# A third buffer for the decoder's normalised rows, written two units ahead

**Profile.** How to read it: one execution, slowest core, us unless ns; L and a number is a source line. 1 busy time by engine, 2 the same in 40 slices (tenths; PEclk the granted TensorE clock), 3 DMA queues, 4 the chain that set the end, 5 groups by cost and what they waited for, 6 DMA issues and landing times. The chain is left out here.

```text
span 751.6 us, 15058 instructions
## 1 busy us (share of the span) xinstructions
PE 678.8 (90%) x4697; PEld 560.6 (75%) x4697; DVE 481.2 (64%) x1877; ACT 336.2 (45%) x958; POOL 217.5 (29%) x384
## 2 busy tenths in 40 slices
PE   2969999999898989879999999978898798999997
PEld 2757677777676767658888888857666587888886
DVE  3566666666666666555767776678753787576765
ACT  2646666666666656533323332256633222223221
POOL 4344444343434343500202013014444333000000
PEclk9999999999999999999999999989999799999999
DMA  8114000000000000000000001020000000000000
GB/s 227 14 32 131 16 7 21 0 21 0 21 0 21 0 15 1 16 1 1 29 2 14 14 14 29 1 57 0 2 1 1 0 1 1 15 1 14 0 16 15
DMA packets 17468, 14.49 MB, mean 19 GB/s; under 512 B 1624, under 2 KB 14480, under 8 KB 17424
## 3 DMA queue, kind: packets, MB, share of 16 engines
q1 hardware_dynamic: 14880, 12.62, 6.2%
q10 hardware_dynamic: 2544, 1.31, 0.6%
HBM read 12.88 MB, written 1.05 MB: 19 GB/s over the span
## 5 line engine op out<-in xcount | busy, mean ns | idle before, releaser
L427 ACT ACTIVATE ARENA<-ARENA,NEGM 128x128 f32<-128x128 f32 (+1 forms) x256 | 114.0, 447 | 99.4 <-DVE NEGM L516 99.4
L558 POOL TENSOR_SCALAR ARENA<-ARENA,RCP 128x128 f32<-128x128 f32 (+1 forms) x256 | 106.7, 437 | 172.1 <-DVE RCP L538 172.1
L848 PEld LDWEIGHTS bank<-W2S,ARENA 128*128 128x128 f32 x1024 | 123.3, 192 | 4.8
L848 PE MATMUL bank<-W2S,ARENA 128*128 128x128 f32 x1024 | 125.0, 276 | 0.0
L802 DVE SCALAR_TENSOR_TENSOR ARENA<-bank,WSL,ARENA 128x128 f32<-128x128 f32 x240 | 67.5, 344 | 50.0 <-PE bank L848 49.8
L833 PE MATMUL bank<-XTHI,SPLITS 128*128 128x512 f32 (+1 forms) x256 | 91.4, 419 | 7.5 <-DVE ARENA L750 7.5
L906 ACT ACTIVATE ARENA<-bank,COLS 128x512 f32<-128x512 f32 x64 | 44.0, 688 | 95.2 <-PE bank L833 94.9
L906 ACT ACTIVATE ARENA<-bank 128x512 f32<-128x512 f32 x64 | 38.3, 599 | 106.3 <-PE bank L833 105.9
L516 DVE CUSTOM_DVE_ANT_0 ARENA<-bank,MB 128x128 f32<-128x128 f32 (+1 forms) x256 | 75.6, 350 | 14.0 <-PE bank L265 13.7
L290 PE MATMUL bank<-ARENA 128*64 128x256 f32 (+1 forms) x512 | 55.7, 337 | 15.6 <-DVE ARENA L434 13.6
L244 PEld LDWEIGHTS bank<-SPLITS 128*128 128x128 f32 x384 | 49.9, 190 | 26.4 <-issue 25.7
(11 more groups left out here) (177 smaller groups left out, 1224.6 us busy)
## 6 DMA issues: line engine op xcount, KB each, us to landing
W1RAW<-in_L_ffn_W SPq DMA_DIRECT2D x8, 256.0 KB, 2.6
CS<-in_ctx SPq DMA_DIRECT2D x8, 128.0 KB, 2.2
X<-in_x ACTq DMA_DIRECT2D x4, 256.0 KB, 10.6
W1RAW<-in_L_ffn_w_gate SPq DMA_DIRECT2D x8, 128.0 KB, 2.1
W1RAW<-in_L_ffn_w_up SPq DMA_DIRECT2D x8, 128.0 KB, 2.2
out_x<-X SPq DMA_DIRECT2D x4, 256.0 KB, 2.3
RAW<-in_L_xattn_Wq SPq DMA_DIRECT2D x2, 256.0 KB, 6.4
RAW<-in_L_xattn_Wk SPq DMA_DIRECT2D x2, 256.0 KB, 7.8
```

Of the source, the lines that this page charges most:

```text
L427: act.activation(SP[k][:, c:c + w], SP[k][:, c:c + w], ACT.Exp, bias=NEGM[k][:, i:i + 1], scale=-1.0, accum_out=RSUM[k][:, i:i + 1]).then_ ...
L558: last = pool.tensor_scalar(SP[k][:, c:c + w], SP[k][:, c:c + w], RCP[k][:, i:i + 1], 1.0, ALU.mult, ALU.mult)
L848: l = pe.matmul(P[4 + e % 2][:, t * D:(t + 1) * D], HT[e % 2][:, j, t * T:(t + 1) * T], W2S[m][:, (2 * e + j) * D:(2 * e + j + 1) * D], st ...
```

**Old kernel.**

| what | value |
| --- | --- |
| time, median of 3 runs | 753.46 us (751.68 to 753.91) |
| the profiled execution, its own time | 753.68 us |
| its span in the profile | 751.6 us |
| TensorE busy | 678.8 us, 90% |
| VectorE busy | 481.2 us, 64% |
| ScalarE busy | 336.2 us, 45% |
| GpSimd busy | 217.5 us, 29% |
| TensorE's mean granted clock | 0.984 of full speed |

**Task.**

```python
sa = attention(y, y, y, causal=True)
y = layernorm(y + sa, g1, beta1)
ca = attention(y, Z, Z, causal=False)
y = layernorm(y + ca, g2, beta2)
h = jax.nn.relu(jnp.einsum('bsd,df->bsf', y, w1) + b1)
ff = jnp.einsum('bsf,fd->bsd', h, w2) + b2
y = layernorm(y + ff, g3, beta3)
```

**Patch.** The rows of unit n go into one of three buffers, the third of which is the first mixture's `W2S[0]`, whose weights are not needed any more. VectorE writes the rows of unit 1 ahead of the loop. In the turn of unit n it then writes the rows of unit n+2, after the copy of the probabilities, where before it wrote those of unit n+1 ahead of that copy. The wait for a free buffer is one residual older. Everything else is the same; the places that read the rows take them from the new buffer.

```diff
--- before.py
+++ after.py
@@ -933,6 +933,10 @@
 
             return a[:, (n % 2) * width:(n % 2 + 1) * width]
 
+        def rows_of(n):
+
+            return (YS[:, 0:U * N], YS[:, U * N:2 * U * N], W2S[0][:, 0:U * N])[n % 3]
+
         def hidden(n, m):
 
             return buf(UPT if m < 2 else UP, n, U * 512)[:, (m % 2) * W:(m % 2 + 1) * W]
@@ -964,10 +968,10 @@
             stage, k = n // UNITS, n % UNITS
             src, group = ((X, G_MIX), (YR, G_SELF), (YR, G_CROSS))[stage]
             dve.wait_ge(s("rstd_ready"), group + k + 1)
-            at_least(dve, s("dres_done"), n - 1)
+            at_least(dve, s("dres_done"), n - 2)
             for t in range(U * QB):
                 tile = k * U * QB + t
-                l = dve.tensor_scalar(buf(YS, n, U * N)[:, t * D:(t + 1) * D], src[:, tile * D:(tile + 1) * D],
+                l = dve.tensor_scalar(rows_of(n)[:, t * D:(t + 1) * D], src[:, tile * D:(tile + 1) * D],
                                       MV[:, tile, 0:1], RSTD[:, tile:tile + 1], ALU.subtract, ALU.mult)
                 if t % QB == QB - 1:
                     l.then_inc(s("dy_ready"), 1)
@@ -976,7 +980,7 @@
 
             stage = n // UNITS
             done = 2 * (n - UNITS)
-            y = buf(YS, n, U * N).rearrange("p (t d) -> p t d", d=D)
+            y = rows_of(n).rearrange("p (t d) -> p t d", d=D)
             full = [128, U * QB, D]
             pool.wait_ge(s("dyt_ready"), U * (n + 1))
             pool.tensor_tensor(y, y, BC[:, 2 * stage - 1, :].unsqueeze(1).to_broadcast(full), ALU.mult
@@ -1017,7 +1021,7 @@
                     t = v * QB + q
                     tok = slice((k * U * QB + t) * D, (k * U * QB + t + 1) * D)
                     l = dve.scalar_tensor_tensor(out=YR[:, tok], in0=s_bank(n, v)[:, q * D:(q + 1) * D],
-                                                 scalar=URCP[:, c + t:c + t + 1], in1=buf(YS, n, U * N)[:, t * D:(t + 1) * D],
+                                                 scalar=URCP[:, c + t:c + t + 1], in1=rows_of(n)[:, t * D:(t + 1) * D],
                                                  op0=ALU.mult, op1=ALU.add)
             l.then_inc(s("dres_done"), 1)
 
@@ -1026,7 +1030,7 @@
             k = n % UNITS
             dve.wait_ge(s("dav_ready"), U * 2 * UNITS + n - 2 * UNITS + 1)
             dve.wait_ge(s("dgb_done"), 2 * (n - UNITS + 1))
-            dve.tensor_tensor(YR[:, k * W:(k + 1) * W], t_bank(n, 0)[:, :], buf(YS, n, U * N), ALU.add
+            dve.tensor_tensor(YR[:, k * W:(k + 1) * W], t_bank(n, 0)[:, :], rows_of(n), ALU.add
                               ).then_inc(s("dres_done"), 1)
 
         def dve_unit_stats(dve, n):
@@ -1063,6 +1067,7 @@
             dve.tensor_scalar(BC[:, 6, :], BC[:, 6, :], GATE[:, 1:2], None, ALU.mult)
             dve.tensor_tensor(BC[:, 4, :], BC[:, 4, :], BC[:, 7, :], ALU.add).then_inc(s("dconst"), 1)
             dve.wait_ge(s("dconst"), 1)
+            dve_unit_normalised(dve, 1)
             for n in range(LAST_UNIT + 1):
                 if n < 2 * UNITS:
                     dve_unit_max(dve, n)
@@ -1072,10 +1077,10 @@
                     dve_final_stats(dve, 0)
                     dve_unit_stats(dve, n - 1)
                     dve_next_normalised(dve, 1, 0, G_DEC[0] + 1)
-                else:
-                    dve_unit_normalised(dve, n + 1)
                 if n < 2 * UNITS:
                     unit_probs(dve, dve.tensor_copy, n, 1)
+                if n + 2 <= LAST_UNIT:
+                    dve_unit_normalised(dve, n + 2)
                 if 1 <= n < LAST_UNIT:
                     dve_unit_stats(dve, n - 1)
                 if n == 2 * UNITS + 2:
@@ -1094,7 +1099,7 @@
                 pe.wait_ge(s("dy_ready"), U * n + v + 1)
                 for k in range(QB):
                     c = v * N + k * D
-                    l = pe.transpose(s_bank(n, v)[:, k * T:(k + 1) * T], buf(YS, n, U * N)[:, c:c + D], ident[:, :])
+                    l = pe.transpose(s_bank(n, v)[:, k * T:(k + 1) * T], rows_of(n)[:, c:c + D], ident[:, :])
                 if stage == 1:
                     for k in range(QB):
                         c = v * N + k * D
@@ -1125,7 +1130,7 @@
 
         def pe_unit_values(pe, n):
             stage = n // UNITS
-            values = context(n % UNITS) if stage == 1 else buf(YS, n, U * N)
+            values = context(n % UNITS) if stage == 1 else rows_of(n)
             for v in range(U):
                 pe.wait_ge(s(f"dpt_done{v}"), n + 1)
                 for q in range(QB):
```

**After the run.** Change in run time: -0.34%.

The changed kernel takes 750.14 us (median of 20 runs) where the kernel before takes 753.34 us (20 runs beside them). The ratio is 0.9966, with a 95% interval of 0.9957 to 0.9976: 0.34% faster, or 2.6 us (1.8 to 3.2 us). One run of the changed kernel (963.5 us, at a mean clock of 0.656) and two of the kernel before (864.77 and 2630.2 us) lie far off the others and are left out of the ratio.

A forecast was written before the change was run, and what follows sets the result against it. It took a loop between VectorE and TensorE to set the end in cross attention, and VectorE to be the limit in causal attention. Terms of -0.1 - 0.8 - 1.5 + 0.2 = -2.2 us gave 751.3 us, range 749.4 to 753.3.

The forecast's parts named there:

- the loop of residual, row transposes, scores and values: Cross attention: VectorE and TensorE loop of 6.84 us a turn; the change takes 0.75 us of normalising out of it.
- Cross turns: Cross attention: new turn of 6.45 us against 6.84 us; 0.1 us saved in one turn, 0.4 us in each of two.
- VectorE's own work: First unit of cross attention: VectorE's turn lasts 6.58 us with 0.24 us idle, so about 6.34 us are its own.
- The wait: Cross attention: VectorE's copy, right behind the residual, waits some 0.25 us for the last transposes of the probabilities.
- The causal turns: VectorE is the limit; the copy's wait loses 0.25 us in one or two turns, 0.37 us idle absorbs part: about +0.2 us.
- The steps into the feed-forward: Into the feed-forward VectorE has no maxima to do; two steps should save 0.75 us each.
- VectorE does the same work as before: VectorE, nearly full, keeps the same work, so the 0.75 us taken from the loop does not all come back.
- The feared case: VectorE's copy wait, some 0.25 us, paid in all seven turns, the 0.75 us never seen: 755.2 us; slower has chance 0.08.

**Why the prediction was right, and which of its terms were off.**

The prediction was 751.3 us, a gain of 2.2 us; the kernel took 750.14 us, a gain of 2.6 us by the ratio (0.9966, 0.9957 to 0.9976). That lies only just beyond the line of 0.3% at which the prediction split its chances (0.44 for faster, 0.48 for within), and the interval reaches to both sides of it. **The main cause is the one it named.** The rows of a unit lie ready when TensorE wants to transpose them, so the normalising has left the loop of residual, row transposes, scores and values. At one clock the change gives back 0.95 us in three cross turns and 2.06 us in two steps into the feed-forward, and 1.27 us are lost ahead of them: 1.8 us in all. Kernels whose clock was held, by extra matmuls in TensorE's idle stretches whose result nobody reads, showed it: 744.62 us with the change against 746.41 us without. The third buffer alone, with the old order, gives back 0.20 us of the 0.95 and 0.30 us of the 2.06, so some 2.5 of these 3.0 us come from the rows' new place.

- **Cross turns: right in the time, not in what sets it.** The prediction took 6.34 us for VectorE's own work and put the turn a little above that, at 6.45 us; it takes 6.43 us, where it took 6.84 us. But VectorE's own part is now 5.86 us, the turn less a wait of 0.57 us at the copy of the probabilities; the 6.34 us held some 0.5 us that are gone in the changed kernel. What sets the turn is 3.28 us from the maxima over ScalarE's exponentials and TensorE's transposes to VectorE's copy, and 3.15 us from there through the normalising and the statistics to the next maxima. The wait was put at 0.25 us and is longer since VectorE reaches the copy earlier. VectorE's 6.34 us and a wait of 0.25 us would have made 6.59 us, so that the hit on 6.45 us is in part luck.
- **The causal turns: right in size.** The copy's wait was to cost 0.2 us in all. At one clock the three turns differ by +0.13, +0.27 and -0.17 us, 0.23 us in all; in the last, the idle time of 0.37 us ahead of the first cross maxima is used up, as the prediction had it.
- **The steps into the feed-forward: too small.** Two steps were to save 0.75 us each, the time from the start of the normalising to the first row transposes, and saved 1.06 and 1.00 us. In the second, residual to row transposes fell by 0.80 us (from 1.46 to 0.66 us), and 0.21 us came on top: before, TensorE's four row transposes took 0.41 and 0.44 us in two pieces, since they waited for the second half of the rows, and in the changed kernel they take 0.65 us in one.
- **The decoder's start: missed.** The prediction has no term for the rows of unit 1, which VectorE now writes ahead of the loop. They stand ahead of the first maxima, which start 4.16 us after the update of X and not 3.13 us. With these rows moved behind the first maxima the start is back at 3.13 us, and the decoder takes 85.5 us where the changed kernel's takes 86.0 us.
- **"VectorE does the same work as before": right for the work, wrong for a wait.** Before, the normalising waited for a buffer that the residual just ahead of it on the same engine gave back. Three buffers with the old order and distance are worth 1.1 us (0.6 to 1.6) at one clock, 0.6 us of it in the causal turns, where the change as a whole loses time. The older wait is met in the changed kernel too; beyond it, being two units ahead and behind the copy is worth about 0.7 us net (1.8 - 1.1). That is a difference of two pairs of kernels with different sets of extra matmuls; no run sets the buffer alone and the whole change side by side at one clock and without delay, and with the clock left free the buffer alone took 749.0 us (6 runs) against 750.14 us.
- **TensorE's clock: not in the prediction.** The spans of the two profiles differ by 4.4 us, and of this 2.4 us lie in a second mixture that was not changed: in its first 28 us the granted clock was 0.82 before and 0.94 after, between the levels of 1.2 and 2.4 GHz. Another 0.5 us lie in the first causal turn, 6.48 us before and 6.08 us after (granted clock 0.89 and 0.94), where at a clock of 1.00 it takes 5.73 and 5.86 us. The changed kernel's runs lie in two groups, about 749.4 and 752.0 us, with mean clocks of 0.987 and 0.982; that the falls in the second mixture are what parts them is likely but not shown, since one run of it alone has a profile. On average the clock added some 0.8 us to the gain (2.6 - 1.8); the intervals of the two numbers overlap, so that size is not settled.

The near hit of the sum is thus partly luck: a missed loss of 1.0 us stood against 0.6 us too little in the last two steps and 0.8 us of the clock. The feared case, a wait at every copy in seven turns and no gain, came true in its first half alone: the copy waits 0.38 to 0.57 us in the turns of units 2 to 7.

The order alone, with two buffers and unit n+1 normalised behind the copy, was slower by 1.4% (763.35 us): there the normalising still stands in the loop, 1.49 us behind the start of the residual's second half and not 0.72 us, and TensorE's clock falls in the middle of cross attention (0.57 from 517 to 521 us, behind idle stretches of 1.25 and 0.48 us).

**What to carry to other kernels.**

When work is moved out of a loop between two engines, look for the loop that takes over and for what the work meets in its new place: here the copy's wait on one side and GpSimd's work on the other made one place the best of those tried in causal attention (ahead of the copy) and another in cross attention (behind it). Choosing it by stage, with unit 1 behind the first maxima, took the decoder at a held clock from 84.5 to 82.7 us, 1.0 us of it at the decoder's start. A buffer more can be worth as much as the new order by itself, if the engine waited for its own last instruction. Where the granted clock falls between stages, compare kernels with the clock held, or by stretches with the same granted clock: one kernel's runs lay up to 5 us apart, which is more than the change.

**What the runs showed of the hardware that was not expected.**

**A tile of VectorE's normalising that meets GpSimd's work lasts until GpSimd is through.** A 128x128 tile of the normalising takes 0.34 us, and one that began beside a running 128x512 operation of GpSimd took 1.11 us in one order and 1.29 us in another; four tiles took 1.88 and 2.06 us, not 1.11 us. In both cases the tile ended 0.09 us after GpSimd's operation. The Trainium skill, in "SBUF — State Buffer", section "SBUF: two separate sides", says that the two engines share a pair of ports which one instruction holds to its end while the other is blocked, and under "Who interferes with whom" it counts `tensor_scalar`, the operation of the normalising, among those that can take the pair. By that rule a tile that comes second would end soon after GpSimd's instruction, however much of that is left, and the traces agree: the two long tiles began 1.02 and 1.20 us ahead of its end.

**Extra matmuls that nobody reads made the kernel faster.** With 11 of them, some 0.9 us each, in TensorE's idle stretches, the kernel before went from 752.56 to 746.41 us (ratio 0.9911, 0.9895 to 0.9926), more than twice what the change brought. In the second mixture, whose own work is the same, the time from its first row transposes to the end fell from 174.7 to 169.5 us, and in its first 28 us the granted clock was 1.00 and not 0.82.
